# A gated cross-attention and expert kernel: softmax inverses spread by DMA and multiplied on GpSimd, logits in four column groups, router norm on GpSimd

### What is the reference?

```python
def xattn(x, y):                      # x: layernorm(tokens), y: context
    q, k, v = x @ Wq + bq, y @ Wk + bk, y @ Wv + bv      # 16 heads of 16
    attn = softmax(q @ k.T / sqrt(16))                    # over 1601 keys
    h = relu((attn @ v) @ W1 + b1)                        # 256 -> 512
    return h @ W2 + b2                                    # 512 -> 256

def ffn(x):                           # x: layernorm(tokens)
    probs = softmax(x @ Wg + bg, axis=tokens)             # 16 experts
    vals, idx = top_k(probs.T, 64)                        # 64 tokens of each
    h = relu(x[idx] @ w1 + b1); h = relu(h @ w2 + b2); h = h @ w3 + b3
    return zeros.at[idx].add(h * vals)

x = x + tanh(g_xattn) * xattn(layernorm(x), ctx)
x = x + tanh(g_ffn) * ffn(layernorm(x))
```

### What does the change do?

For the first three blocks the inverses are stored to a scratch tensor in device memory, read back by two DMAs that repeat each head's row 16 times, and multiplied with the attention output by GpSimd; the two spreading matmuls and VectorE's multiplies remain for the last block only. The router's deviation and norm of these blocks are done by GpSimd with a power of -0.5; ScalarE's square root remains for the last block only. The transposes and the logits stand one key tile later. The logits, in all blocks, are eight matmuls of 128 tokens, written to four groups of 32 output partitions, and ScalarE reads them in four pieces.

```diff
...
 SPREAD = 0.85
 
 
-MLP_UNITS = [(4, "bc0"), (5, "bc1"), (6, "w1_0"), (7, "w1_1"), (8, "w1_2"), (9, "w1_3"), (11, "w2_0"), (12, "w2_1")]
-LN_UNITS = [(5, "tr0"), (6, "tr1"), (8, "lg")]
+BC_UNITS = [(0, "bc0"), (0, "bc1")]
+MLP_UNITS = [(6, "w1_0"), (7, "w1_1"), (8, "w1_2"), (9, "w1_3"), (11, "w2_0"), (12, "w2_1")]
+LN_UNITS = [(6, "tr0"), (7, "tr1"), (9, "lg")]
 NEG_AT = 10
 
 TILE_CHUNKS = [ACH // KT] * KT
...
         att_moved, rden_ready = [sem(f"att_moved{i}") for i in range(2)], sem("rden_ready")
         den_moved, den_inverted = [sem(f"den_moved{i}") for i in range(2)], sem("den_inverted")
         logit_stored = sem("logit_stored")
+        inv_stored, inv_spread, att_scaled = sem("inv_stored"), sem("inv_spread"), sem("att_scaled")
+        inv_rows = split_own[:, 0, 0:2 * QB].rearrange("p (k n) -> p k n", k=2)
 
         x2_free, xn2_free = sem("x2_free"), sem("xn2_free")
 
...
 
                 wait(sp, pv_out, s.count(1, 1))
                 if s.g == 0 and s.n0 >= NG:
-                    wait(sp, spare_free, Step(s.n0 - NG, s.r).use("bc1") + 1)
+                    sp.wait_ge(att_scaled, 2 * (s.n0 // NG))
                 sp.dma_start(den[s.g * 128 // NG:(s.g + 1) * 128 // NG, :],
                              pv_raw[DH:128:32, s.g % 2, :]).then_inc(den_moved[s.g % 2], 16)
                 for h in range(HG):
                     r0 = (s.g % 2) * HG * DH + h * DH
                     sp.dma_start(att_raw[r0:r0 + DH, s.g // 2, :],
                                  pv_raw[32 * h:32 * h + DH, s.g % 2, :]).then_inc(att_moved[s.g % 2], 16)
+
+            def spread_inverses(b):
+
+                wait(sp, den_inverted, b.block(1))
+                wait(sp, att_scaled, b.block(scale=2))
+                sp.dma_start(inv_scr.rearrange("h (c n) -> (h c) n", n=64), den_inv[:, :]).then_inc(inv_stored, 16)
+                sp.wait_ge(inv_stored, b.block(1, 16))
+                for k in range(2):
+                    sp.dma_start(inv_rows[:, k, :], inv_scr[k * HM:(k + 1) * HM, :].rearrange("h (o n) -> h o n", o=1)
+                                 .broadcast_to([HM, DH, QB])).then_inc(inv_spread, 16)
 
             def move_inverses(b):
 
...
                     wait(sp, scores_ready, s.count(TILES, -TILES))
                     load_q(s.after(2))
                 if s.n0 >= NG and s.g == 0:
-                    move_inverses(prev)
+                    spread_inverses(prev)
                 if s.n0 > NG and s.g == 1:
                     store_xn2(prev)
                     store_logits(prev)
...
                 pool.tensor_tensor(out=part(c, 2, n), in0=rest[:, 0:n], in1=part(c, 1, n),
                                    op=ALU.subtract).then_inc(split_g, 1)
 
+            pool.wait_ge(half_ready, 1)
             pool.wait_ge(b2_scaled, 1)
             for t in range(T // 128):
                 if t == 0:
                     pool.wait_ge(ln_out, T // 128)
                 pool.tensor_tensor(out=x_in[:, t, :], in0=x_in[:, t, :], in1=b2_sb[:, :],
                                    op=ALU.add).then_inc(x_biased, 1)
+
+            def scale_attention(b):
+                pool.wait_ge(inv_spread, 32 * (b + 1))
+                for parity in range(2):
+                    pool.wait_ge(att_moved[parity], NG // 2 * ATT_DMAS * (b + 1))
+                if b:
+                    pool.wait_ge(spare_filled, Step(NG * b).use("w1_3", b - 1) + 1)
+                else:
+                    pool.wait_ge(proj_filled, NPROJ + KT)
+                for k in range(2):
+                    pool.tensor_tensor(out=att_t[:, k, :], in0=inv_rows[:, k, :], in1=att_raw[:, k, :],
+                                       op=ALU.mult).then_inc(att_scaled, 1)
+
+            def router_norm(b):
+                pool.wait_ge(ln_mean, QT * (NB + b + 1))
+                pool.tensor_scalar(std[:, 0:QT], moments[:, 0:QT, 1], EPS, None, ALU.add).then_inc(var_ready, 1)
+                pool.wait_ge(var_ready, b + 1)
+                pool.tensor_tensor(out=rstd[:, 0:QT], in0=std[:, 0:QT], in1=minus_half[:, :],
+                                   op=ALU.pow).then_inc(ln_rstd, 1)
+                pool.wait_ge(ln_rstd, NB + b + 1)
+                pool.wait_ge(xn2_free, 16 * b + 1)
+                if b:
+                    pool.wait_ge(spare_filled, Step(NG * b).use("tr1", b - 1) + 1)
+                else:
+                    pool.wait_ge(xt_filled, 2 * NB)
+                for t in range(QT):
+                    pool.tensor_scalar(xn2[:, t, :], x2[:, t, :], moments[:, t, 0:1], rstd[:, t:t + 1],
+                                       ALU.subtract, ALU.mult).then_inc(ln_out, 1)
+
+            for b in range(NB - 1):
+                scale_attention(b)
+                router_norm(b)
             def gather(pairs, into, sems, table, index, rows, count):
                 for a in pairs:
                     if index is token_slot:
...
                 elif name == "lg":
                     wait(act, spare_filled, b.use(name) + 1)
                     if s.n0 == STEPS:
-                        act.activation(finalists[:, TOP:TOP + QB], ps_m[0:EX, :], ACT.Identity,
-                                       bias=bg_sb[:, :]).then_inc(last_logits, 1)
-                    act.activation(logits[:, bass.ds(b.block(scale=QB), QB)], ps_m[0:EX, :], ACT.Identity,
-                                   bias=bg_sb[:, :]).then_inc(spare_free, 1)
+                        for t in range(QT):
+                            last = act.activation(finalists[:, TOP + t * 128:TOP + (t + 1) * 128],
+                                                  ps_m[32 * t:32 * t + EX, 0:128], ACT.Identity, bias=bg_sb[:, :])
+                        last.then_inc(last_logits, 1)
+                    for t in range(QT):
+                        at = b.block(scale=QB) + t * 128
+                        last = act.activation(logits[:, at:at + 128], ps_m[32 * t:32 * t + EX, 0:128], ACT.Identity,
+                                              bias=bg_sb[:, :])
+                    last.then_inc(spare_free, 1)
 
             def router_std(b):
                 wait(act, ln_mean, b.block(1, QT) + NB * QT)
...
                                        scale=SCALE).then_inc(exp_done, 1)
                     if kt == 0 and s.n0 >= 1:
                         pv_copy(s.after(-1))
-                    if kt == 2 and s.n0 > NG and s.g == 1:
-                        router_std(Step(s.n0 - NG, s.r))
                     for name in units.get(kt, []):
                         unit(s, name)
 
...
                     half = int(name[3])
                     if half == 0:
                         wait(dve, x2_free, b.block(scale=16) + 1)
+                        wait(dve, ln_out, b.block(0, QT) + NB * QT)
                         dve.wait_ge(x_biased, T // 128)
                     wait(dve, spare_filled, b.use(name) + 1)
                     tiles = slice(2 * half, 2 * half + 2)
...
             def denominators(b):
                 for parity in range(2):
                     wait(dve, den_moved[parity], b.block(1, NG // 2 * 16))
+                wait(dve, inv_stored, b.block(scale=16))
                 dve.reciprocal(den_inv[:, :], den[:, :]).then_inc(den_inverted, 1)
 
             def router_stats(b, half):
...
                     for half in range(2):
                         if kt == half:
                             router_stats(prev, half)
-                        if kt == 3 + half:
-                            router_norm(prev, half)
                 for at, name in plan(s.n0):
                     if at == kt:
                         unit(s, name)
...
                 wait(pe, spare_free, b.use(name if s.n0 < STEPS else first_of(name)))
                 if name.startswith("bc"):
                     if name == "bc0":
-                        wait(pe, rden_ready, b.block(1, 16))
+                        pe.wait_ge(rden_ready, 16)
                     last = pe.matmul(ps_m[:, :], spread[:, int(name[2]), :], rden[:, :], start=True, stop=True)
                 elif name.startswith("w1_"):
                     m = int(name[3])
+                    if m == 0 and s.n0 < STEPS:
+                        pe.wait_ge(att_scaled, b.block(1, 2))
                     for k in range(2):
                         last = pe.matmul(ps_m[:, :], w1_sb[:, k, m * 128:(m + 1) * 128], att_t[:, k, :],
                                          start=k == 0, stop=k == 1)
...
                                             ident[:, :])
                 elif name == "lg":
                     for k in range(2):
-                        last = pe.matmul(ps_m[0:EX, :], wg_sb[:, k, :], xn2_t[:, k, :], start=k == 0, stop=k == 1)
+                        for t in range(QT):
+                            last = pe.matmul(ps_m[32 * t:32 * t + EX, 0:128], wg_sb[:, k, :],
+                                             xn2_t[:, k, t * 128:(t + 1) * 128], start=k == 0, stop=k == 1)
                 last.then_inc(spare_filled, 1)
 
```

(16 more changed lines are left out.)

### What does the profiler show before the change?

The page is one execution under the profiler, slowest core; times in us unless marked ns, Lnnn a source line. Parts: engine busy times, 40 slices in busy tenths (PEclk is TensorE's granted clock), DMA queues, the critical chain, the costliest instruction groups (busy, mean ns, idle before and its releaser), DMA issues.

```text
span 868.5 us, 11737 instructions
## 1 busy us (share of the span) xinstructions
PE 786.1 (91%) x4286; PEld 286.7 (33%) x4286; DVE 625.9 (72%) x1231; ACT 517.1 (60%) x1019; POOL 83.3 (10%) x84
## 2 busy tenths in 40 slices
PE   7687899999999999999999999999999999984960
PEld 4433232322333422233334222233342222453430
DVE  4379988888886587888856888888567878438330
ACT  3434577777775487777755877776557779431210
POOL 0034600000000000000000000000000000340561
PEclk8889799999999999999999999999999999996995
DMA  7798301010010020110100200101011160391235
GB/s 211 169 255 168 92 1 27 1 25 10 17 27 1 2 74 3 26 26 1 27 2 6 69 9 20 26 1 28 0 36 39 44 201 11 115 351 39 58 34 103
DMA packets 45973, 51.14 MB, mean 59 GB/s; under 512 B 7662, under 2 KB 43103, under 8 KB 45136
## 3 DMA queue, kind: packets, MB, share of 16 engines
q1 hardware_dynamic: 43340, 45.14, 19.7%
q0 software_dynamic: 2576, 5.25, 3.3%
HBM read 33.67 MB, written 16.24 MB: 57 GB/s over the span
## 4 chain that ended last, share of the span: by engine, by line
PE 79%; DVE 6%; ACT 6%; DMA 4%; issue 2%; SPq 1%; POOL 0%; POOLq 0%; ACTq 0%
PE ps_v L1218 23%; PE ps_s L1241 21%; PE ps_a L1162 17%; ACT region L785 3%; PE ps_m L1198 3%; PE ps_m L1192 3%; PE ps_s L1337 3%; PE ps_s L1125 3%; DVE cmax L889 2%; PE ps_a L1166 1%; DMA q_scr<-cand_space 1%; PE ps_m L1188 1%; PE ps_m L1208 1%; DMA bqk<-in_bqk 1%; PE ps_a L1319 1%
## 5 line engine op out<-in xcount | busy, mean ns | idle before, releaser
L889 DVE TENSOR_REDUCE cmax<-ps_a 128x1 f32<-128x512 f32 x768 | 484.3, 682 | 111.6 <-PE ps_a L1162 111.5
L785 ACT ACTIVATE region<-ps_s 128x512 f32<-128x512 f32 (+1 forms) x807 | 420.5, 608 | 145.3 <-PE ps_s L1241 145.0
L1241 PE MATMUL ps_s<-region 99*128 99x512 bf16 (+1 forms) x807 | 306.2, 385 | 6.1 <-ACT region L785 5.0
L1162 PE MATMUL ps_a<-region 96*128 96x512 bf16 x768 | 294.0, 386 | 16.7 <-DMA region<-q_scr 9.3
L1218 PE MATMUL ps_v<-region 128*17 128x512 f32 (+1 forms) x1664 | 219.0, 598 | 0.7 <-ACT region L785 0.6
L1241 PEld LDWEIGHTS ps_s<-region 99*128 99x128 bf16 (+1 forms) x807 | 79.5, 99 | 227.9 <-ACT region L785 161.7
L1162 PEld LDWEIGHTS ps_a<-region 96*128 96x128 bf16 x768 | 75.9, 99 | 109.9 <-DVE cmax L889 49.4
L618 POOL DMA_INDIRECT token_slot<-cand_id_scr,place_slot x8 | 8.4, 1046 | 644.7 <-DVE place_slot L1041 642.6
L1218 PEld LDWEIGHTS ps_v<-region 128*17 128x17 f32 (+1 forms) x1664 | 27.6, 95 | 72.3 <-ACT region L785 66.1
L1113 PE MATMUL ps_s<-zeros 128*128 128x256 f32 x88 | 25.9, 459 | 14.5 <-DVE finalists L1030 13.3
L749 ACT ACTIVATE xn_t<-ps_m,b_sb 128x512 f32<-128x512 f32 x13 | 8.9, 687 | 37.0 <-PE ps_m L1192 37.0
(11 more groups left out here) (158 smaller groups left out, 465.5 us busy)
## 6 DMA issues: line engine op xcount, KB each, us to landing
region<-in_ew SPq DMA_DIRECT2D x10, 1024.0 KB, 11.5
region<-q_scr SPq DMA_DIRECT2D x16, 192.0 KB, 3.4
region<-k_scr SPq DMA_DIRECT2D x4, 600.4 KB, 7.5
x_in<-in_x SPq DMA_DIRECT2D x4, 512.0 KB, 8.2
region<-q_scr SPq DMA_DIRECT2D x16, 128.0 KB, 3.1
odd_sum<-zeros SPq DMA_DIRECT2D x1, 2048.0 KB, 10.6
att_raw<-pv_raw SPq DMA_DIRECT2D x64, 32.0 KB, 1.9
out<-x SPq DMA_DIRECT2D x4, 512.0 KB, 3.7
```

The source lines that it names most:

```text
L785: act.activation(probs[0:keys, (s.g * KT + kt) % 2, h, :], score_bank(s, j)[0:keys, :], ACT.Exp, scale=SCALE).then_inc(exp_done, 1)
L889: dve.reduce_max(into[:, h, t, c:c + 1], bank, AX.X).then_inc(a_free, 1)
L1162: last = pe.matmul(bank, q_rows[s.g][0:PARTS, h, cols], k_rows[s.g][0:PARTS, h, c * 512:(c + 1) * 512], start=True, stop=True)
L1241: pe.matmul(score_bank(s, j)[0:keys, :], k_rows[s.g][0:PARTS + 3, h, kt * 128:kt * 128 + keys], q_rows[s.g][0:PARTS + 3, h, :], start=True ...
```

### How long did it take before?

| what | value |
|---|---|
| median of three runs | 874.92 us |
| profiled execution: its own time, span | 870.33 us, 868.5 us |
| TensorE matmul busy | 786.1 us (91%) |
| VectorE busy | 625.9 us (72%) |
| ScalarE busy | 517.1 us (60%) |
| GpSimd busy | 83.3 us (10%) |
| chain that ended last, by engine | TensorE 79%, VectorE 6%, ScalarE 6%, DMA 4% |
| row maximum on VectorE, 128x512, 768 times | 682 ns each |
| multiply by the inverses on VectorE, 128x512 | 692 ns each |
| router norm on VectorE, 128x256, 16 times | 409 ns each |
| 128x512 two-operand operation on GpSimd, prologue | 1153 ns each |
| table load on ScalarE | 1283 ns each |
| move of the inverses (32 KB) in the last chain | 2.32 us |
| load of query rows, 192 KB, issue to landing | 3.4 us |

### Faster or slower?

The edit saved 1.5% of the run time.

The changed kernel takes 861.06 us (median of six runs, 859.82 to 863.84) where the kernel before took 874.56 us (six runs, 871.71 to 875.94). The ratio is 0.9851, with a 95% interval of 0.9827 to 0.9874: 11.0 to 15.1 us less. The profiled execution took 861.65 us, with a span of 859.8 us against 868.5 us before.

A forecast was written before the change was run, and what follows sets the result against it. TensorE was taken to set the loop's pace; 5.1 us per block, 15 us for three, became 14 us gained in total, from 874.9 to 861 us, 8 times in 10 between 855 and 869 us.

The forecast's parts named there:

- The spreading matmuls cost 2.1 us per block: Score tiles holding the two spreading matmuls, each loop block: 7.70 us against a plain 5.57 us, so 2.1 us gained.
- The new chain just fits in front of W1, or costs about a microsecond: Store, broadcast loads, GpSimd multiplies before the first MLP matmul: 9 to 10.5 us in 10.5 us, or a microsecond lost per block.
- The square root costs 2.0 us per block, all of which is won: Two tiles around ScalarE's square root and its table loads: 7.59 us, 2.0 us above the beat, gained by using GpSimd.
- The logits save about 1 us per block: Logits matmuls in each loop block: 1.70 us becomes 0.5 to 0.9 us with four column groups, about 1 us gained.
- VectorE's relief counts nothing: VectorE loses two multiplies and the norm in the loop; TensorE hardly waited for it, so no gain was counted.
- In the tail, shorter logits and more copies cancel: In the tail, the shorter logits and eight small ScalarE copies instead of two were to about cancel.
- the allowance: Between 15 us for three blocks and 14 us total; the longer chain to the first MLP matmul might cost time.

### Why was the prediction right, and which terms of it were off?

The kernel went from 874.6 to 861.1 us. **The main cause is that the loop runs at TensorE's pace, and two things that stood in that path were taken out**: two spreading matmuls in each of three steps, and two table loads of ScalarE with a square root between them in each of three more. With the spread put back on TensorE and the multiplies on VectorE, those steps went from 51.9 us to 54.1 us, exactly their length before, and the kernel took 866.5 us; in its trace the two matmuls put off the score matmuls by 0.96 us each. With the square root alone added again, TensorE waited 1.22 us for ScalarE, the router steps went from 40.4 to 41.8 us and the kernel took 864.9 us. Together that is 2.1 + 1.4 = 3.5 of the 4.0 us that each block lost.

Term by term:

- *The spreading matmuls cost 2.1 us per block.* Right: the three steps lost 2.15, 1.97 and 2.15 us, of which 1.9 us is the time of the two matmuls.
- *The new chain just fits in front of W1, or costs about a microsecond.* Right, and just so. It was estimated at 9 to 10.5 us, with 10.5 us of room between the end of the inversion and W1. From the end of the inversion to the end of GpSimd's multiplies it took 9.9, 10.5 and 9.3 us in the three blocks, and in the middle one it came 0.2 us late. The pieces differ from the estimate in both directions: the store was put at 2.3 us and took 1.8, 2.5 and 1.6 us, the loads at 4 to 5 us and landed 5.1 to 5.5 us after the first was issued, GpSimd's two multiplies at 2.3 us and took 2.5 us.
- *The square root costs 2.0 us per block, all of which is won.* This step failed in its size: 1.4 us. The prediction read 7.59 us for two tiles against a beat of 5.57 us and took the difference as the gain. But two waits make up that difference, one behind the other, as the timeline of TensorE in the kernel before shows:

```profile
478.04 0.38 PE L1241 MATMUL ps_s<-region 99*128 99x512 bf16 x1
478.86 0.39 PE L1162 MATMUL ps_a<-region 96*128 96x512 bf16 x1 [0.44 <-DVE cmax L889]
...
481.17 0.38 PE L1162 MATMUL ps_a<-region 96*128 96x512 bf16 x1
482.79 0.39 PE L1241 MATMUL ps_s<-region 99*128 99x512 bf16 x1 [1.24 <-ACT region L785]
```

Such matmuls otherwise start 0.22 us apart. The first pair is 0.82 - 0.22 = 0.6 us late, for VectorE, which has the router statistics to do beside the row maxima; the second is 1.62 - 0.22 = 1.4 us late, for ScalarE and its table loads. Only the second went with the square root. The first is still in the kernel after, where TensorE waits the same 0.44 us for VectorE, and with the statistics taken over 16 of the 256 columns the router step fell by another 0.8 us, to 39.6 us. Whether short statistics would have gained anything while the square root still stood on ScalarE was not run.
- *The logits save about 1 us per block.* This step failed: 0.3 us. TensorE's part was as forecast, 1.88 us before and 0.62 us after. But the result now stands in four partition groups and ScalarE reads it in four pieces, 1.48 us instead of 0.68 us. The prediction counted these pieces in the tail and forgot them in the loop, where the next exponentials queue behind them and TensorE then waits 0.81 us. With only one of the four pieces copied, the rest of those logits left out, the router step fell from 40.4 to 39.4 us; with the old wide logits it rose only to 40.7 us. The 1.26 us between these two is TensorE's whole saving.
- *VectorE's relief counts nothing.* Nearly right for the norm: of the 1.84 us that the router step lost, 1.4 are the square root and 0.3 the logits, and at most 0.2 us are left over, around the transposes. Not right for the multiplies: both put on VectorE in one tile, with the spread still done by DMA, they cost 0.5 to 0.7 us per step. In the kernel before each stood in a tile that a spreading matmul stretched from 2.84 to 3.8 or 3.9 us, and VectorE idled 0.7 to 1.0 us ahead of each.
- *In the tail, shorter logits and more copies cancel.* Nearly: from the last attention copy to the first round of the selection it was 32.70 us before and 32.41 us after.

The sum of the loop is thus 11.9 us, not the 15 us of the terms or the 14 us after the allowance. The medians differ by 13.5 us, with an interval of 11.0 to 15.1 us that holds the 11.9 as well as the 14. What the medians show beyond the loop could not be traced to anything in the change; prologue and tail scatter by about 2 us each from one execution to the next, and in later runs the kernel before had medians of 871.8 and 870.7 us instead of 874.6 us. That the point forecast of 861 us hit the median was therefore partly luck: two terms were too large, by 0.6 and 0.7 us per block.

The Trainium skill, "ScalarE: Activation LUTs", section "What ACT_TABLE_LOAD costs", gives an activation with a pointer bias about 280 ns plus 0.833 ns per element, and about 93 ns of overlap between neighbours. By that, an estimate, 128 columns take 387 ns and 512 take 707 ns. The trace agrees with the lengths: 0.36 us a piece in the tail's chain and 0.68 us for the wide copy, which is why four quarter pieces cost more than twice one whole. It does not show the overlap between the pieces, which start 0.37 us apart and take 1.48 us together. The same section puts a table load at 1283 ns, as the trace has it, and adds a drain of 1380 ns to each switch; the traces have no such drain, since in the run with the square root added the first load follows the last exponential within 0.03 us, and root, load and next exponential follow within 0.02 us of each other. Here the measurement decides.

The Trainium skill, "TensorEngine Tiling (Array Packing)", section "PSUM Bottleneck", warns that "After 4× TensorE speedup, PSUM copy may become bottleneck". The run with one piece copied shows that here: TensorE's part became three times as fast, and the copy took most of it back.

### What carries over to other kernels?

A stall that is seen on one engine is not the price of its cause. Before counting a stretched tile as a gain, split its excess by what TensorE waited for: here 0.6 of the 2.0 us belonged to VectorE, as one row of TensorE's waits said, and stayed when ScalarE's table loads were gone. When a packed matmul spreads its result over partition groups, price the reads as well: if the reader is the engine that feeds the path, four quarter reads can cost most of what the packing saves. And a spare engine that is slower for the same work can still be the better place as long as its chain ends before the consumer needs it: here GpSimd's two multiplies took 2.5 us against 1.3 us on VectorE, and the step was 0.5 to 0.7 us shorter with them on GpSimd.

### What did the runs show of the hardware that was not expected?

- A power of -0.5 on only 128x4 elements took GpSimd 1043 ns, nearly as long as its 128x512 multiply (1276 ns), while an addition on the same 128x4 took 238 ns. It had room here.
- GpSimd's subtract-and-multiply of 128x256 took 1222 ns against 409 ns for the same on VectorE, a factor of 3.0; the two-input multiply of 128x512 took 1276 ns against 684 ns for the same operands on VectorE, a factor of 1.9. The Trainium skill, "GPSIMD Engine Reference", section "Elementwise — side-by-side cycle accounting", has 1.96 for a two-input addition of 2048 elements; the trace agrees for two inputs.
- GpSimd's work beside the loop did not slow VectorE's row maxima, which read PSUM: four in a row took 2.48 us while GpSimd did the router norm, as they did elsewhere, and their mean over the execution was 682 ns before and after.
